# DLRM tower on one core: whole tables as chunks, ScalarE's share of the comparisons, another order at both ends, and a gate on the gathers

### What does this kernel compute?

```python
e = stack([tbl_f[ids[:, f]] for f in range(26)], axis=1)      # (2048, 26, 128)
combined = concatenate([e, x[:, None, :]], axis=1)            # (2048, 27, 128)
z = einsum('bfd,bgd->bfg', combined, combined)[:, triu_i, triu_j]   # 351 pairs
h = maximum(concatenate([z, x], axis=1) @ W_top1 + b_top1, 0)  # 479 -> 512
h = maximum(h @ W_top2 + b_top2, 0)                            # 512 -> 256
y = h @ W_top3                                                 # 256 -> 1
```

### What was edited?

- A table is one chunk: row 8p + k of the table goes to partition p, so each partition takes 4 KB in one piece, 125 partitions in two DMAs (0 to 111, 112 to 124). The cast is one 1024-wide instruction on ScalarE, the subtraction one on VectorE. Six stages of 4 KB take the place of eleven of 2 KB. The eight fills of a unit all have 125 rows (before: seven of 128 and one of 104).
- In steps 0 and 1 the last fill of every unit (8 of 64) is made by ScalarE, with two activations: |id - row| and then relu(1 - that).
- TensorE's order in the front: unit (1, 0) moves ahead of quad(0, 4) and products(0); every later unit of step 1 moves one place forward. VectorE has two more chunks and four more comparisons ahead of `keep_gram(0)`.
- SP's ids of step 2: unit 0 ahead of `spread(0)`, units 1 and 2 ahead of `fetch_z(0)`; those of step 1 in the order 3, 4, 0, 1, 2.
- In step 6 products(13) goes ahead of unit (7, 4) and layer 3.
- GpSimd waits, from tile 2 on, until the Gram products of the tile two before are done.

```diff
-KT = -(-OH_ROWS // P)
+KT = 8
+OH_P = OH_ROWS // KT
+ACT_STEPS = 2
+PIECES = ((0, OH_P // 16 * 16), (OH_P // 16 * 16, OH_P))
+def act_makes(t, h):
+    return t < ACT_STEPS and h == FILLS - 1
-        NSTAGE = 11
-        with nc.sbuf_tensor("stage", [P, NSTAGE, 512], F32) as stage:
+        NSTAGE = 6
+        with nc.sbuf_tensor("stage", [P, NSTAGE, KT * D], F32) as stage:
@@ gpsimd
                 if tile < 2:
                     pool.wait_ge(idx_in[tile], 16)
+                else:
+                    pool.wait_ge(gram_done, GBANKS * (tile - 1))
@@ sync
+            def load_chunk(n):
+                if n >= NSTAGE:
+                    sp.wait_ge(chunk_l, n - NSTAGE + 1)
+                rows_of = oh_tables[n].rearrange("(p k) d -> p (k d)", k=KT)
+                for a, b in PIECES:
+                    sp.dma_start(stage[a:b, n % NSTAGE, :], rows_of[a:b, :]).then_inc(chunk_in[n % NSTAGE], 16)
...
+            for n in range(2, NOH):
+                load_chunk(n)
+                if n == NOH - 3:
+                    load_ids(1, 3)
+                    load_ids(1, 4)
+                    for o in range(FIRST_UNITS):
                         load_ids(1, o)
             load_x(1)
+            load_ids(2, 0)
             spread(0)
+            load_ids(2, 1)
+            load_ids(2, 2)
+            sp.wait_ge(chunk_l, NOH)
             fetch_z(0)
             load_weights()
+            load_ids(2, 3)
+            load_ids(2, 4)
@@ scalar
+            def make(t, o):
+                n = fill_at(t, o, FILLS - 1)
+                act.wait_ge(ids_in[o], ids_loaded(t, o))
+                if n >= BUFS:
+                    act.wait_ge(onehot_used, n - BUFS + 1)
+                to = onehot[n % BUFS][0:OH_P, 0:FILL]
+                nc.scalar.activation(to.rearrange("p (a b) -> p a b", a=RUNS), ids_b[0:OH_P, o, :, 0:RUN], ACT.Abs, bias=last_row[0:OH_P]
+                                     ).then_inc(distance_made, 1)
+                act.wait_ge(distance_made, made_by_act(t, o))
+                nc.scalar.activation(to, f32(to), ACT.Relu, bias=1.0, scale=-1.0).then_inc(onehot_act, 1)
...
+            make(0, 0)
+            chunk(0)
+            chunk(1)
             keep_x(0)
+            chunk(2)
+            chunk(3)
+            make(0, 1)
             keep_unit(0, 0)
             keep_quad(0, 0)
+            chunk(4)
+            make(0, 2)
+            chunk(5)
...
@@ vector
+            makes(0, 0, 4)
+            chunk(0)
+            makes(0, 4, FILLS)
+            chunk(1)
+            for n in range(2, UNIT * FIRST_UNITS):
+                makes(0, FILLS // 2 * n, FILLS // 2 * (n + 1))
+                chunk(n)
             makes(1, 0, FILLS)
+            chunk(6)
+            chunk(7)
+            makes(1, FILLS, FILLS + 4)
             keep_gram(0)
+            makes(1, FILLS + 4, 3 * FILLS)
+            chunk(8)
+            chunk(9)
+            makes(1, 3 * FILLS, ALL)
             keep_gram(1)
@@ tensor
             quad(0, 3)
+            unit(1, 0)
             quad(0, 4)
             products(0)
-            unit(1, 0)
+            unit(1, 1)
             quad(1, 0)
...
-                layer3(t - 1)
-                unit(t + 1, 4)
-                products(b)
+                if t < STEPS - 2:
+                    unit(t + 1, 4)
+                    layer3(t - 1)
+                    products(b)
+                else:
+                    products(b)
+                    unit(t + 1, 4)
+                    layer3(t - 1)
```

More of the change, by code:

```diff
@@ L159, in tower_kernel, with chunk_count, parts_of @@
         f32 = lambda ap: ap.bitcast(F32)
[L162 to L189, removed]
+        def chunk_count(n):
+            return 16 * len(PIECES) * (n // NSTAGE + 1)
+        def parts_of(n):
+            return stage[0:OH_P, n % NSTAGE, :], [tab[0:OH_P, n, part].rearrange("p k d -> p (k d)") for part in range(2)]
         def unit_at(t, o):
@@ L195, in fill_at, with made_by_act, made_by_dve @@
             return unit_at(t, o) * FILLS + h
+        def made_by_act(t, o):
+            return min(unit_at(t, o) + 1, unit_at(ACT_STEPS, 0))
+        def made_by_dve(t, o, h):
+            return fill_at(t, o, h) + 1 - made_by_act(t, o) + (act_makes(t, FILLS - 1) and h < FILLS - 1)
         def ids_loaded(t, o):
@@ L364, in _, with chunk @@
         def _(act):
[L365 to L369, removed]
+            def chunk(n):
+                act.wait_ge(chunk_in[n % NSTAGE], chunk_count(n))
+                at, (hi, _) = parts_of(n)
+                nc.scalar.copy(hi, at).then_inc(chunk_h, 1)
+            def make(t, o):
[8 more added lines that the diff above has]
+                nc.scalar.activation(to, f32(to), ACT.Relu, bias=1.0, scale=-1.0).then_inc(onehot_act, 1)
             def keep_unit(t, o):
@@ L429, in _ @@
                 act.dma_start(dst[:], src).then_inc(small_in, 16)
[L430 to L434, removed]
+            act.wait_ge(row_made, 2)
+            make(0, 0)
+            chunk(0)
+            chunk(1)
             keep_x(0)
-            chunks_to(6, 8)
+            chunk(2)
+            chunk(3)
+            make(0, 1)
             keep_unit(0, 0)
             keep_quad(0, 0)
-            chunks_to(8, 12)
+            chunk(4)
+            make(0, 2)
+            chunk(5)
             keep_unit(0, 1)
             keep_quad(0, 1)
-            chunks_to(12, 16)
+            chunk(6)
+            make(1, 0)
             keep_unit(0, 2)
@@ L479, in _ @@
                 keep_quad(b, 3)
-                keep_unit(t + 1, 4)
-                keep_gram(b)
+                if t < STEPS - 2:
+                    keep_unit(t + 1, 4)
+                    keep_gram(b)
+                else:
+                    keep_gram(b)
+                    keep_unit(t + 1, 4)
             t, a, b = STEPS - 1, TILES - 2, TILES - 1
@@ L511, in _, with chunk @@
         def _(dve):
[L512 to L516, removed]
+            def chunk(n):
+                dve.wait_ge(chunk_h, n + 1)
+                at, (hi, lo) = parts_of(n)
+                nc.vector.tensor_tensor(lo, at, f32(hi), ALU.subtract).then_inc(chunk_l, 1)
             def make(t, o, h):
                 n = fill_at(t, o, h)
+                if act_makes(t, h):
+                    return
                 if h == 0:
@@ L564, in _ @@
             dve.wait_ge(row_made, 1)
-            per = NCHUNKS // UNITS
+            nc.vector.tensor_scalar(last_row[:], row_of[:, KT - 1:KT], -1.0, None, ALU.mult).then_inc(row_made, 1)
             ALL = UNITS * FILLS
[L567 to L573, removed]
+            makes(0, 0, 4)
[5 more added lines that the diff above has]
+                chunk(n)
             makes(1, 0, FILLS)
+            chunk(6)
+            chunk(7)
+            makes(1, FILLS, FILLS + 4)
             keep_gram(0)
[L576 to L581, removed]
+            makes(1, FILLS + 4, 3 * FILLS)
+            chunk(8)
+            chunk(9)
+            makes(1, 3 * FILLS, ALL)
             keep_gram(1)
@@ L589, in _ @@
                 makes(t + 2, 0, FILLS)
-                keep_y(t - 1)
-                keep_gram(b)
-                makes(t + 2, FILLS, BUFS)
+                if t < STEPS - 2:
+                    keep_y(t - 1)
+                    keep_gram(b)
+                    makes(t + 2, FILLS, BUFS)
+                else:
+                    keep_gram(b)
+                    keep_y(t - 1)
             t, a, b = STEPS - 1, TILES - 2, TILES - 1
@@ L606, in unit @@
                 if t < 2:
-                    pe.wait_ge(chunk_l, 2 * UNIT * (o + 1))
+                    pe.wait_ge(chunk_l, UNIT * (o + 1))
                 for h in range(FILLS):
                     m = fill_at(t, o, h)
[L610 to L619, removed]
+                    if act_makes(t, h):
+                        pe.wait_ge(onehot_act, made_by_act(t, o))
+                    else:
+                        pe.wait_ge(onehot_made, made_by_dve(t, o, h))
+                    for j in range(UNIT):
+                        for part in range(2):
+                            last = nc.tensor.matmul(
+                                ps_o[n % 2][:, j, :], tab[0:OH_P, UNIT * o + j, part, h, :],
+                                onehot[m % BUFS][0:OH_P, STEP * j:STEP * (j + 1)], start=(h, j, part) == (0, 0, 0),
+                                stop=(h, j, part) == (KT - 1, UNIT - 1, 1), skip_group_check=True)
                     last.then_inc(onehot_used, 1)
```

63 lines of the change are left out of this document (28 added, 35 removed).

### Where does the old version spend its time?

The page is one execution under the profiler, slowest core; times in us unless marked ns, Lnnn a source line. Parts: engine busy times, 40 slices in busy tenths (PEclk is TensorE's granted clock), DMA queues, the critical chain, the costliest instruction groups (busy, mean ns, idle before and its releaser), DMA issues.

```text
span 371.4 us, 9558 instructions
## 1 busy us (share of the span) xinstructions
PE 335.2 (90%) x4024; PEld 310.7 (84%) x4024; DVE 238.5 (64%) x385; ACT 121.9 (33%) x229; POOL 257.3 (69%) x271
## 2 busy tenths in 40 slices
PE   0656879999999999999999999999999999967896
PEld 0646879788898999899889999899889989857795
DVE  6995499599485966679276957689277946010010
ACT  2473221332233323342233323242333224241422
POOL 5877787777777777777777777777777777775000
PEclk9998898999999999999999999999999999999999
DMA  7976228344244443434243433434243413334020
GB/s 188 287 202 196 77 73 259 91 114 101 58 120 102 123 98 98 121 104 113 58 121 100 126 91 107 112 109 113 59 136 89 117 51 108 83 108 116 19 69 4
DMA packets 40351, 41.02 MB, mean 110 GB/s; under 512 B 17119, under 2 KB 33983, under 8 KB 40308
## 3 DMA queue, kind: packets, MB, share of 16 engines
q1 hardware_dynamic: 30737, 22.44, 22.2%
q0 software_dynamic: 8448, 17.32, 17.4%
q10 hardware_dynamic: 1123, 0.64, 0.7%
HBM read 33.01 MB, written 7.36 MB: 109 GB/s over the span
## 4 chain that ended last, share of the span: by engine, by line
PE 79%; POOL 6%; DMA 4%; DVE 3%; issue 3%; ACT 3%; SPq 1%; ACTq 0%
PE ps_o L616 36%; PE ps_g L643 15%; PE ps_l L667 10%; PE ps_l L693 7%; PE ps_t L628 6%; POOL rows L257 6%; PE ps_l L669 3%; ACT h L404 2%; DMA turn<-gram 2%; DMA rows<-tbl,idx 2%; DVE onehot L525 1%; DVE tab L515 1%; PE ps_l L713 1%; DMA idx<-ids_g 1%; ACT emb L382 1%
## 5 line engine op out<-in xcount | busy, mean ns | idle before, releaser
L257 POOL DMA_INDIRECT rows<-tbl,idx x264 | 256.4, 971 | 82.9 <-issue 79.0
L525 DVE TENSOR_SCALAR onehot<-ids_b,row_of 128x513 fp32r<-128x513 int16 (+1 forms) x304 | 201.5, 740 | 18.3 <-PE ps_o L616 16.2
L616 PE MATMUL ps_o<-onehot,tab 128*128 128x256 f32 (+1 forms) x1216 | 163.4, 292 | 19.2 <-DVE tab L515 13.7
L616 PEld LDWEIGHTS ps_o<-onehot,tab 128*128 128x128 f32 (+1 forms) x1216 | 153.0, 194 | 24.7 <-issue 20.1
L539 DVE COPY gram<-ps_g 128x432 f32<-128x432 f32 x32 | 19.5, 608 | 93.1 <-PE ps_g L643 81.4
L375 ACT COPY emb<-ps_o 128x512 f32<-128x512 f32 x38 | 30.3, 797 | 129.1 <-PE ps_o L616 129.1
L643 PEld LDWEIGHTS ps_g<-emb 128*54 128x54 f32 x2048 | 54.7, 132 | 10.8 <-ACT emb L382 4.7
L643 PE MATMUL ps_g<-emb 128*54 128x54 f32 x2048 | 58.4, 216 | 5.2 <-ACT emb L382 3.5
L382 ACT COPY emb<-ps_t 128x512 f32<-128x512 f32 x66 | 43.0, 674 | 1.0 <-PE ps_t L628 0.7
L628 PE MATMUL ps_t<-ident,rows 128*128 128x128 f32 x264 | 39.0, 276 | 3.9 <-DMA rows<-tbl,idx 3.2
L667 PE MATMUL ps_l<-z,w_sb 117*128 117x256 f32 x168 | 40.9, 379 | 1.7 <-issue 1.7
(11 more groups left out here) (27 smaller groups left out, 50.0 us busy)
## 6 DMA issues: line engine op xcount, KB each, us to landing
turn<-gram SPq DMA_DIRECT2D x62, 91.1 KB
ids_b<-ids_oh SPq DMA_DIRECT2D x35, 129.0 KB, 3.6
rows<-tbl,idx POOLq DMA_INDIRECT x264
z<-turn SPq DMA_DIRECT2D x64, 40.5 KB
stage<-tbl SPq DMA_DIRECT2D x10, 256.0 KB, 5.3
stage<-tbl SPq DMA_DIRECT2D x10, 192.0 KB
turn<-gram SPq DMA_DIRECT2D x62, 21.1 KB
xs<-x SPq DMA_DIRECT2D x8, 128.0 KB, 2.2
```

The source lines that it names most:

```text
L257: nc.gpsimd.indirect_dma_start(out=rows[m % RING][:, i, :], out_offset=None, in_=gathered[GATHERED.index(f)] if f in GATHERED else oh_tabl ...
L525: nc.vector.tensor_scalar(onehot[n % BUFS][0:r, 0:FILL].rearrange("p (a b) -> p a b", a=RUNS), ids_b[0:r, o, :, 0:RUN], row_of[0:r, h:h + ...
L616: last = nc.tensor.matmul(ps_o[n % 2][:, j, :], tab[0:r, UNIT * o + j, part, k, :], onehot[m % BUFS][0:r, STEP * j:STEP * (j + 1)], start= ...
```

### What were the times without the change?

| | us |
|---|---|
| median of three runs | 373.95 |
| lowest and highest | 373.89, 375.94 |
| profiled execution, its own time | 373.27 |
| its span, first to last instruction | 371.4 |

### What was expected?

VectorE was taken to bound the front, POOL a close second, TensorE the full steps. Products(15) moving from 351.45 to 345.2 made the span 365.15; adding 1.87 and 0.68 gave 367.7, stated as 367.6 us, range 365.0 to 373.0.

### What happened to the run time?

Run time went down by 2.8%.

The changed kernel takes 364.5 us (median of four, 363.45 to 365.32) against 374.88 (a fourth run of the kernel before, 375.82, has moved its median up from 373.95): a ratio of 0.9721, 95% interval 0.9672 to 0.977. The forecast was 367.6 with 365.0 as the lower end, so the direction was right and the gain larger than the range allowed. In the profiled executions the span goes from 371.4 to 363.5 us, 7.9 less; the forecast's sum had 6.25 less.

What follows compares the result with a forecast made beforehand.

Steps and rivals of the forecast that it cites:

- the sentence on the full step: Steps on TensorE: a step lasts 41.46 us with 40.97 busy, and the change cannot make it shorter than TensorE's work.
- Through the steps the 7.5 stay: Middle steps: the front's 7.5 us gain carries through unchanged, so products(12) ends at 302.1 instead of 309.64.
- POOL's pauses: Gathers in the front held beside runs of six subtractions: two pauses of 2.9 us each, 5.8 us in all.
- POOL 2 to 3 us sooner: Front on POOL: the case of fewer pauses, said to give little: 366.5 us, inside the forecast.
- Rival 1: POOL in the front: each long subtraction holds a gather, POOL 5.5 us later, time 372.2 us; chance 10%.
- the forecast's own rule for the end: End: products(15) starts 2.7 us landing plus 1.53 us after tile 15's last gather starts, at 345.2 against 351.45.
- The front: Up to the end of products(1): 7.5 us shorter, ending at 67.5, with POOL's rows (63.9) deciding over VectorE (63.3).
- the landing: Gathered rows: 2.7 us from a gather's issue to landing, 2.2 from the dense input plus 0.5 for longer issue.
- VectorE's way: Front on VectorE: through 8.2 us sooner, last comparison at 61.1, products(1) 2.2 us later at 63.3.
- the walk: VectorE's front followed call by call: first unit near 13.3, stall of 2.7 + 1.2 us left, comparisons done at 61.1.
- The gate: POOL before tile 14: waiting for products(12) loses 1.0 us, paid at tile 15's gathers; earlier gates cost nothing.
- Step 6: The other order there brings products(13), write-out and layer 1 forward 4.03 us, but POOL covers it: counted 0.

Runs made afterwards that it cites:

- e5: The kernel before with one edit, layer 3 moved behind unit 4 in steps 1 to 5: 369.51 us, 0.9898 of the kernel before.
- e1: The changed kernel with layer 3 ahead of unit 4 again in steps 1 to 5: 366.75 us, 0.9835 of the kernel before.
- e12: The changed kernel run again, unedited: 363.8 us, 0.9752 of the kernel before.
- e9: The changed kernel without the gate, step 5's outputs stored later, each subtraction in two halves with one comparison between: 359.69 us, 0.9644 of the kernel before.
- e6: The changed kernel with all comparisons on VectorE, none on ScalarE: 369.01 us, 0.9867 of the kernel before.
- e2: The changed kernel without the gate on the gathers: 363.61 us, 0.9748 of the kernel before.
- e3: The changed kernel with step 5's outputs stored behind the write-out and return of tile 13's Gram products: 364.95 us, 0.9764 of the kernel before.
- e7: The changed kernel with step 6 in its old order, gate kept: 364.98 us, 0.9758 of the kernel before.
- e11: The changed kernel without the gate, step 5's outputs stored later, each subtraction in two halves directly side by side: 365.02 us, 0.9773 of the kernel before.
- e10: The changed kernel without the gate, step 5's outputs stored later, one-input multiplications by 1 replacing the subtractions: 363.06 us, 0.9722 of the kernel before.

### Why was the prediction wrong?

**The step that failed** is the sentence on the full step: "nothing that the change does to a full step can make it shorter than TensorE's work", and with it "Through the steps the 7.5 stay". It was read as if 40.97 busy of 41.46 us left nothing. The 0.49 us between them is layer 3's wait, the diff moves layer 3 in every step and not only in step 6, and the term was left out. With the overlap that a waiting call loses, it measures 0.72 us a step, five times, and the middle is 3.7 us shorter. e5 shows it alone (3.3 us by the medians), e1 its loss.

**POOL's pauses** were the second term at fault: they were taken as before and shrank by 2.4 us. The forecast had the case (POOL 2 to 3 us sooner) and gave it little, because VectorE would hold the front and the gate would wait for products(12). With the middle 3.7 us shorter the gate opened at 299.0 and not at 302.1, and the last gather started at 338.03 (forecast 341.0). Rival 1, longer subtractions holding more, had the mechanism right and the sum wrong: a run of six 0.4 us pieces held as long as its 2.6 us, and whole tables between comparisons are shorter runs.

**Both misses were needed.** By the forecast's own rule for the end (last gather, 2.7 us, 1.53 us), the shorter middle alone would bring products(15) from 345.2 only to POOL's 344.2, which is the 366.7 that it names. With POOL 2.4 us sooner as well, products(15) starts at 341.8 and the time is 364.3. This is an estimate from its rows; e12 has 341.89.

**The front** was forecast 7.5 us shorter and measures 6.9 in the profile and 7.8 in e12; the profiled execution has products(1) at 5.00 us instead of 3.60, at a granted clock of 0.66. The choice of bound was right, the rows come last, but its two terms were off and cancelled, which is luck: the last gather started at 57.31 instead of 59.71, and from its start to the quad it took 4.4 us (4.2 in e12), where 2.7 had been given to the landing. VectorE's way came out close behind for a like reason. The last comparison ended at 59.1 (forecast 61.1), but the change puts two quads behind the last unit where one stood, so that products(1) follows it 3.2 us later in e9, where rows are early, and 2.7 in e6, and not 2.2. The other steps of the walk held: stall 2.55 (forecast 3.9), first unit at 13.05 (13.3).

**The gate** cost 0.74 us at tile 14, near the 1.0 worked out, and e2 shows that the time does not feel it. The landing of 2.7 us after the start of a gather was right at the end: in e3 the last one starts at 338.04 and its quad at 340.71.

**Step 6** was given 0 because POOL covers it, and e7 shows no difference. On the way the forecast missed a queue: SP's store of step 5's outputs, now behind a later layer 3, held tile 13's write-out by 5 us. The end came out 1.4 us longer than forecast in the profiled execution and 0.7 in e12. In the first, products(14) took 5.95 us instead of 3.62, at a granted clock of 0.66 (row 320.00:330.00). What part the late write-out has is not shown: e3 took it away and gained nothing.

**The sum again.** In e12's profile the front is 0.2 us shorter than forecast, the middle 3.7 shorter and the end 0.7 longer, together 3.3 below the forecast's span of 365.15. The first profiled execution (front 0.6 longer, end 1.4 longer) is only 1.65 below it; the rest of the 3.1 us between 367.6 and 364.5 is that the forecast put the median 0.68 us above the profiled execution, and it lay 0.8 below.

### What carries over to other kernels?

Where an engine is 99% busy, find the row that holds the other 1% and ask whether the diff touches it: 0.5 us of waiting in each step was worth 1% of the time alone (e5) and up to 0.8% in the changed kernel (e1). A diff that moves a call in a branch of a loop moves it in the other branch too; read both. Gains in different stretches do not add up when a second bound lies close behind: the front alone gave 0.978, all of it 0.9752. When removed waits bring nothing, look for the late partner: here rows at POOL's 1.25 us a gather, and they came sooner by an edit on VectorE, by keeping subtractions apart. And where a row puts a wait down to an engine, look in the kernel what that call waits for.

### What did the runs show of the hardware that was not expected?

A gather that is caught by two-input subtractions on VectorE ends 0.82 to 0.83 us after the end of one of them: 13.18 against 12.35 in the kernel before (the forecast read 0.95), 52.09 against 51.26 in e11, 50.76 against 49.94 in the changed kernel. In these three it is the last of a run, in the changed kernel's at 32.62 the first of two. Keeping the pieces apart (e9) removed 4.2 us from POOL, at 0.07 us more on VectorE for each table.

TensorE's clock was down in some products that followed a wait for rows, and not in others. In e3, 1.9 us of waiting behind a busy stretch was followed by 5.5 us at 0.75 and 1.1 us more for the same products, in e10 2.90 us of waiting by products at 0.58 (5.58 us instead of 3.60). But in e10 products(14) came after 1.42 us of waiting and took 3.60, and in the kernel before a stretch with many waits kept the full clock:

```profile
327.00:337.90 10.90, 6.22 (x160) 5.30 (x155) 1.45 (x3) 4.34 (x8) 8.16 (x10) 1.00 0.40 110
```

In e9, with 0.5 us of waiting, it stayed at full speed too. So a wait went before the loss in e3 and e10, but what sets the loss off stays open.
